# Softmax mixture layer: f16 hi/lo dispatch and combine parts turned by DMA, values read by VectorE, and another order on TensorE and ScalarE

## The chip, the core and the metric

The kernel runs on one NeuronCore of a Trainium2 chip. A core has a TensorE (PE in the profile, its weight loads PEld), a VectorE (DVE), a ScalarE (ACT), a GpSimd (POOL), a SyncE (SP) that here only issues DMAs, and 16 DMA engines. The metric is the device time of one execution in microseconds, less being better.

## The reference, cut to what matters

The input x has the shape (16, 512, 256). There are two layers, each followed by a residual sum and a layer norm: an attention with a sigmoid in the place of a softmax (16 heads of 16), and a soft mixture of 16 experts with 16 slots each.

```
x_norm = layernorm(x) * ln_w + ln_b
q = l2norm(heads(x_norm @ Wq));  k = l2norm(heads(x_norm @ Wk));  v = heads(x @ Wv)
modulation = sigmoid((q k^T - 0.29514) * 15) * (q gq)[:, None] * (k gk)[None, :]
x = layernorm(x + (modulation @ v) @ Wo + bo)

xn = layernorm(x) * gamma + beta
logits = einsum('bnd,des->bnes', l2norm(xn) * scale, l2norm(mu))
dispatch = softmax(logits, axis=n);  combine = softmax(logits, axis=(e, s))
slot_in  = einsum('bnd,bnes->besd', xn, dispatch)
slot_out = gelu(slot_in @ w1 + b1) @ w2 + b2
x = layernorm(x + einsum('besd,bnes->bnd', slot_out, combine))
```

## The kernel before, in words

A chunk is 128 rows (tokens); a batch is four chunks, and there are 64 chunks. The first and long part is a software pipeline over slots s = -10 to 75. In slot s every engine runs its part of `slot(i, s)`, for different chunks: c = s + 8 is loaded and normalised, s + 7 projected to values and queries/keys, s + 6 gets its bias and its sums of squares, s + 5 its normalised q and k, s + 4 is stacked by a DMA transpose; s itself is a quarter of a batch of attention; s - 4 gets the output projection and the residual, s - 5 the second norm, s - 6 the logits of the mixture, s - 7 their transposes. j = s mod 4 says which quarter. The softmax exponentials of batch b run at j = 2 two batches later, and its dispatch and combine at j = 3, 0, 1, 3 behind that. Slots 16 to 47 are a hardware loop of four turns of eight slots (`slots`, L234); the others are written out. Each engine's order within a slot is written by hand; there is no planner. Engines meet in counting semaphores, and each engine works strictly in its own order, SP's DMA issues too.

The work of a slot around the change:

- PE (`slot`, L911): four score units, `scores(i, s, u)` (L711), each two pairs of f16 matmuls into two PSUM banks in turn; each bank waits until ACT's sigmoid has read it. `weighted_sum` (L729) multiplies the sigmoids by the gated values. `project_v` (L773) writes bank f0, `project_qk` (L782), `gates`, one half of the dispatch transposes and `slot_inputs` (L898) share bank f1; output projection, logits, their transposes, the combine transposes and the other half of the dispatch transposes share b0. `misc_may_start` and `b0_emptied` hold the waits for this sharing.
- ACT (`slot`, L590): eight sigmoids of 128x1024 (L576), between them the copies of the transposed logits (L616), the squares (L627), the values (L638), the gates (L646), the slot inputs (L651), the f16 part of the dispatch (L604, L659) and half of the combine weights (L601). At j = 2 the exponentials (L673, L677) with a table load before and after.
- DVE (`slot`, L1261): the norms, the bias of q and k (L1101), the shift of the values (L1093), z and its two f16 parts (L1078 to L1088), sums of squares (L1109), the logits' scaling (L1234), a clamp (L1113), then normalised q and k (L1119) and their parts, the residual y (L1167) and the second norm up to its clamp of xss (L1203) and f16 parts (L1216). `normalise_dispatch` (L1251) scales the dispatch weights, `split_dispatch` (L1219) makes their low part, `copy_combine` (L1237) copies the other half of the combine weights.
- POOL (`slot`, L511): `output_norm`, `input_norm` (which gives rstd, L489), `key_gates`, then rn, the power -1/2 of 32 sums of a row (L529, recorded at L465), the bias sum (L536) and xrn (L544).
- SP (`slot`, L420): the transposing DMAs of xn (L416), of the stack (L400) and of z (L408), the loads of x, the store of x1 (L442) and of the combine weights (L449).

At slot 66 `load_experts` (L374) issues the expert weights. Behind the last slot a second block runs the expert layers for all batches at once (L1389 to L1481), stores the slots' outputs to DRAM through a ring of four buffers, and then goes through the 16 batches: loads of x1, combine weights and slot outputs, an f32 matmul by the combine weights (L1427), the residual, a norm and the store of the output.

Three of the waits that the prediction speaks of:

```
dve.wait_ge(rstd_ready, per_slot(i, c + 1))      # L1077, before z
pool.wait_ge(sums_clamped, per_slot(i, c + 1))   # L526, before rn
pool.wait_ge(xss_clamped, per_slot(i, c + 1))    # L540, before xrn
```

## Time and profile before

| | |
|---|---|
| median of three runs | 1101.02 us (1093.42 to 1103.37) |
| the profiled execution | 1098.3 us, its span 1096.1 us |
| mean granted TensorE clock | 0.925 |
| PE busy | 900.1 us (82%), 5780 matmuls |
| DVE busy | 761.1 us (69%) |
| ACT busy | 750.8 us (68%), of it the sigmoids 496.6 |
| POOL busy | 725.6 us (66%), of it rn 362.9 |
| bytes moved by DMA | 124.40 MB, mean 113 GB/s |

The profile gives busy time by engine, groups of instructions by source line, waits (who waited for whom, in total), and instructions in order of time. Times are us from the span's start, the mean of a group in ns. The attention's slots take from about 80 to 900 us, their drain up to 976, the experts up to 1011, and the combining to the end. The PE busy time is of overlapping matmuls, so it overstates PE.

### The profile page before, as it was taken

Reading aid. Unit: us, or ns where it says so; the run is one execution under the profiler, and the core shown is the slowest. Engines: PE = TensorE matmul, PEld = TensorE weight load, DVE = VectorE, ACT = ScalarE, POOL = GpSimd, SP = SyncE. Lnnn points to the kernel's source line nnn. Section 1 sums busy time; section 2 is a strip of 40 time slices with the busy share of each in tenths; the row PEclk is TensorE's granted clock in tenths of the full one; section 3 lists DMA queues with packets and bytes.
Section 4 is the critical chain, followed back from the end, with each engine's and each line's share of the span. In section 5 each row is a group of like instructions: output and inputs, shape, how many; then the busy total and the mean of one; then the engine's idle time right before and its main releaser. Section 6 shows DMA issues by size and latency. Waiting matters only on the chain. (4 is left out here: it accounts for less than half of the span.)

```text
span 1096.1 us, 20221 instructions
## 1 busy us (share of the span) xinstructions
PE 900.1 (82%) x5780; PEld 390.6 (36%) x5780; DVE 761.1 (69%) x2417; ACT 750.8 (68%) x1112; POOL 725.6 (66%) x1016
## 2 busy tenths in 40 slices
PE   5478988899898889888988998989898972564974
PEld 2222232333333334333333333333332321442863
DVE  6666777878778777878786778787875451523876
ACT  1368768888888788878886888887879861130334
POOL 3888888888888788878786878887883321200232
PEclk8579999999999999999999999999999986687998
DMA  4345344444454344434443444554343119135895
GB/s 109 76 97 97 75 99 88 87 97 102 101 109 99 79 106 108 98 76 108 95 99 74 101 96 96 113 104 98 87 102 78 53 39 264 48 114 195 286 383 201
DMA packets 276643, 124.40 MB, mean 113 GB/s; under 512 B 214225, under 2 KB 274385, under 8 KB 276433
## 3 DMA queue, kind: packets, MB, share of 16 engines
q1 hardware_dynamic: 265776, 113.90, 43.1%
q10 hardware_dynamic: 10784, 9.58, 2.7%
q8 instruction: 30, 0.49, 0.2%
q14 instruction: 53, 0.43, 0.1%
HBM read 43.75 MB, written 29.36 MB: 67 GB/s over the span
## 5 line engine op out<-in xcount | busy, mean ns | idle before, releaser
L576 ACT ACTIVATE res<-score 128x1024 f32<-128x1024 f32 x512 | 496.6, 1036 | 118.7 <-PE score L724 118.5
L465 POOL TENSOR_TENSOR rn<-sums,minus_half 128x32 f32<-128x32 f32 x64 | 362.9, 5671 | 74.5 <-DVE sums L1113 74.4
L741 PE MATMUL coll_ps<-res,vpad 128*32 128x512 f32 x2048 | 268.8, 604 | 1.1 <-DVE coll L1159 1.0
L724 PE MATMUL score<-stack 64*128 64x512 f16 x1024 | 174.8, 395 | 48.8 <-ACT res L576 45.2
L465 POOL TENSOR_TENSOR xrn<-xss,minus_half 128x1 f32<-128x1 f32 x64 | 43.5, 680 | 109.9 <-DVE xss L1203 109.9
L724 PEld LDWEIGHTS score<-stack 64*128 64x128 f16 x1024 | 39.3, 94 | 215.7 <-ACT res L576 162.3
L769 PE MATMUL f<-wqk_hi,zT 128*128 128x512 f16 x256 | 92.9, 405 | 4.8 <-DVE disp L1224 2.0
L1465 POOL TENSOR_TENSOR orstd<-ovar,minus_half 128x4 f32<-128x4 f32 x16 | 16.5, 1031 | 113.4 <-DVE ovar L1501 103.6
L1447 ACT ACTIVATE res<-qk,oshift,orstd 128x256 f32<-128x256 f32 x64 | 33.2, 589 | 63.4 <-POOL oshift L1468 40.2
L769 PE MATMUL f<-wv_hi,zT 128*128 128x272 f16 x256 | 64.6, 314 | 13.9 <-DMA zT<-z_parts 11.8
L1078 DVE TENSOR_SCALAR z<-xs,mv,rstd 128x256 f32<-128x256 f32 x64 | 26.4, 413 | 67.8 <-POOL rstd L465 67.7
L741 PEld LDWEIGHTS coll_ps<-res,vpad 128*32 128x32 f32 x2048 | 44.8, 108 | 75.3 <-issue 60.1
L818 PE MATMUL b<-wo,coll 128*128 128x256 f32 x240 | 66.5, 399 | 0.6 <-DVE logit L1234 0.6
L1167 DVE TENSOR_TENSOR y<-b,xr 128x256 f32<-128x256 f32 x60 | 25.2, 421 | 56.1 <-PE b L818 56.0
L818 PEld LDWEIGHTS b<-wo,coll 128*128 128x128 f32 x240 | 41.7, 189 | 45.0 <-issue 36.9
L769 PE MATMUL b<-mu_hi,xnT 128*128 128x256 f16 x232 | 53.8, 297 | 4.5 <-DMA xnT<-xn_parts 4.3
L769 PE MATMUL f<-wqk_lo,zT 128*128 128x512 f16 x128 | 51.8, 405 | 0.0
L536 POOL TENSOR_TENSOR xr<-xr,bo_all 128x256 f32<-128x256 f32 x64 | 50.9, 795 | 0.0
L906 PE MATMUL f<-disp,xn_parts 128*128 128x256 f16 x384 | 50.4, 294 | 0.0
L769 PEld LDWEIGHTS f<-wqk_hi,zT 128*128 128x128 f16 x256 | 26.1, 102 | 62.9 <-issue 25.1
L1129 DVE TENSOR_TENSOR hl<-qn,hl 128x512 f16<-128x512 f32 x64 | 44.3, 692 | 5.0 <-ACT hl L584 2.9
L1182 DVE TENSOR_SCALAR x<-y,ymv,yrstd 128x256 f32<-128x256 f32 x64 | 26.2, 410 | 30.6 <-POOL yrstd L465 30.6
(201 smaller groups left out, 1841.1 us busy)
## 6 DMA issues: line engine op xcount, KB each, us to landing
xs<-in_L_attn_x_dram SPq DMA_DIRECT2D x64, 128.0 KB, 3.0
xr<-in_L_attn_x_dram SPq DMA_DIRECT2D x64, 128.0 KB, 2.3
x_scratch<-x SPq DMA_DIRECT2D x64, 128.0 KB, 2.1
combine_scratch<-combT SPq DMA_DIRECT2D x32, 256.0 KB, 2.5
out_dram<-res ACTq DMA_DIRECT2D x16, 512.0 KB, 5.3
slot_out_scratch<-res SPq DMA_DIRECT2D x32, 128.0 KB
coll<-slot_out_scratch SPq DMA_DIRECT2D x16, 256.0 KB, 7.4
logit<-x_scratch SPq DMA_DIRECT2D x6, 512.0 KB, 5.5
```

Of the source, the lines that this page charges most:

```text
L465: return nc.gpsimd.tensor_tensor(dst, src, minus_half[:, 0:n], ALU.pow)
L536: nc.gpsimd.tensor_tensor(xr[:, c % 4, :], xr[:, c % 4, :], bo_all[:], ALU.add)\
L576: nc.scalar.activation(res[:, u, 2 * t:2 * t + 2, :], score_ps[t][:, :, :], ACT.Sigmoid, bias=-THRESH * SHARP, scale=SHARP).then_inc(sig_d ...
L724: last = nc.tensor.matmul(score_ps[t][:, odd, :], stack[rows, b % 2, 1, pair, k * P:(k + 1) * P], stack[rows, b % 2, 0, pair, :], start=Tr ...
L741: last = nc.tensor.matmul(coll_ps[32 * q:32 * q + 32, :], vpad[:, b % 2, k, pair, HD * odd:HD * odd + 2 * HD], res[:, 2 * (w // 2) + q // ...
L769: last = nc.tensor.matmul(dst, a[:, k, :], w[:, k, :], start=(k == 0 and n == 0), stop=(k == KC - 1 and n == 2))
L818: last = nc.tensor.matmul(wo_bank(c), coll[:, b % 2, k, j * P:(j + 1) * P], wo[:, k, :], start=(k == 0), stop=(k == KC - 1))
L906: last = nc.tensor.matmul(f1[:, k * ES:(k + 1) * ES], xn_parts[:, b % 2, t, x_part, k * P:(k + 1) * P], disp[:, w_part, t, :], start=(t == ...
L1078: nc.vector.tensor_scalar(z[:], xs[:, c % 4, :], mv[:, c % 4, 0:1], rstd[:, c % 4:c % 4 + 1], ALU.subtract, ALU.mult).then_inc(z_ready, 1)
L1129: nc.vector.tensor_tensor(hl[:, c % 2, :, 3, :], heads(qn[:, :]), hl[:, c % 2, :, 0, :], ALU.subtract)\
L1182: nc.vector.tensor_scalar(x1[:, c % 2, :], y[:, c % 2, :], ymv[:, c % 2, 0:1], rs, ALU.subtract, ALU.mult)\
L1447: nc.scalar.activation(out_sb[:, b % 2, t, :], y2[:, b % 2, t, :], ACT.Identity, scale=orstd[:, b % 2, t:t + 1], bias=oshift[:, b % 2, 1, ...
```

## The change

The dispatch weights are no longer transposed by PE and copied by ACT. `normalise_dispatch` writes them as two f16 parts (high, and the remainder) on DVE, and one transposing DMA turns both parts of a batch at j = 0. `slot_inputs` waits for that DMA. The combine weights are split by DVE into two f16 parts (`split_combine`, at j = 0), turned by one transposing DMA at j = 1 and stored by one DMA at j = 2, with the same bytes as before. The slot outputs are stored as two f16 parts too, made by ACT and a second DVE pass; the last matmul of the kernel is three f16 matmuls instead of one f32. The values are read from PSUM by DVE in the pass that shifts them, and ACT's copy goes; the mean is taken times rstd by POOL (mean_v), and the key gates are scaled by sd_v. On PE, ACT and DVE the order within a slot is another. The buffer of qk has two places instead of four.

```
@@ slot on SP
-                    half, b = j // 2, s // TC - 3
-                    if j in (1, 3) and batch_ok(b):
-                        sp.wait_ge(combT_copied, per_batch(i, 2 * b + half + 1, 2))
-                        dst = comb_dram[bass.ds(per_batch(i, b), 1), :, :, half * 2 * P:(half + 1) * 2 * P]
-                        sp.dma_start(dst.rearrange("b p k n -> (b p) k n"),
-                                     combT[:, half, :].rearrange("p (k n) -> p k n", k=KC))\
-                            .then_inc(comb_stored[half], 16)
+                    b = s // TC - 3
+                    if j == 0 and batch_ok(b):
+                        sp.wait_ge(disp_split, 4 * b + 4)
+                        if b >= 1:
+
+                            sp.wait_ge(slot_ready, b)
+                        sp.dma_start_transpose(disp[:, :, :, :, :].rearrange("p a k t n -> p (a k t) n"),
+                                               disp_es[:, :, :, :].rearrange("p a k t -> p (a k t)")).then_inc(disp_turned, 16)
+                    if j == 1 and batch_ok(b):
+                        sp.wait_ge(comb_split, 2 * b + 2)
+                        if b >= 1:
+
+                            sp.wait_ge(comb_stored, 16 * b)
+                        sp.dma_start_transpose(combT[:].rearrange("p (a n) -> p a n", n=P),
+                                               comb_parts[:, :, :, :].rearrange("p t a n -> p (t a n)")).then_inc(comb_turned, 16)
+                    if j == 2 and batch_ok(b):
+                        sp.wait_ge(comb_turned, 16 * (b + 1))
+                        sp.dma_start(comb_dram[b], combT[:]).then_inc(comb_stored, 16)
@@ input_norm on POOL
+                    nc.gpsimd.tensor_tensor(sd_v[:, k], var_eps[:, k], rstd[:, k], ALU.mult).then_inc(sd_ready, 1)
                     if c >= 4:
-                        pool.wait_ge(v_copied, per_slot(i, c - 3))
-                    nc.gpsimd.tensor_tensor(sd_v[:, k], var_eps[:, k], rstd[:, k], ALU.mult).then_inc(sd_ready, 1)
+                        pool.wait_ge(v_shifted, per_slot(i, c - 3))
+                    nc.gpsimd.tensor_tensor(mean_v[:, k], mv[:, c % 4, 0:1], rstd[:, k], ALU.mult).then_inc(mean_ready, 1)
@@ slot on ACT
                     if attn:
                         sigmoid(i, s, 0)
-                    b = s // TC - 3
-                    if j == 1 and batch_ok(b):
-                        act.wait_ge(combT_ready, per_batch(i, 2 * b + 1, 2))
-                        if b >= 1:
-                            act.wait_ge(comb_stored[0], per_batch(i, 16 * b, 16))
-                        nc.scalar.activation(combT[:, 0, :], b0[:, :], ACT.Copy).then_inc(combT_copied, 1)
-                    if j == 0 and batch_ok(b):
-                        act.wait_ge(disp_ready, per_batch(i, 2 * b + 2, 2))
-                        nc.scalar.activation(disp[:, 0, 2:4, :], b0[:, :].rearrange("p (t n) -> p t n", t=2), ACT.Copy)\
-                            .then_inc(disp_copied, 1)
-
-                    if attn and j != 3:
-                        sigmoid(i, s, 1)
...
-
-                    if attn:
-                        sigmoid(i, s, 2)
-                    c = s + 7
-                    if chunk_ok(c):
-                        act.wait_ge(v_ready, per_slot(i, c + 1))
-                        act.wait_ge(sd_ready, per_slot(i, c + 1))
-                        if c >= 4:
-                            act.wait_ge(v_gated, per_slot(i, c - 3))
-                        nc.scalar.activation(v_raw[:, c % 4, :], f0[:, 0:D + H], ACT.Copy, scale=sd_v[:, c % 4:c % 4 + 1])\
-                            .then_inc(v_copied, 1)
...
-                    b = s // TC - 2
-                    if batch_ok(b) and j == 3:
-                        act.wait_ge(disp_ready, per_batch(i, 2 * b + 1, 2))
-                        if b >= 1:
-                            act.wait_ge(slot_ready, per_batch(i, b))
-                        nc.scalar.activation(disp[:, 0, 0:2, :], f1[:, :].rearrange("p (t n) -> p t n", t=2), ACT.Copy)\
-                            .then_inc(disp_copied, 1)
-
+                    if attn:
+                        sigmoid(i, s, 2)
@@ project_v on PE
-                        pe.wait_ge(v_copied, per_slot(i, c))
+                        pe.wait_ge(v_shifted, per_slot(i, c))
@@ slot_inputs on PE
-                    pe.wait_ge(disp_split, per_batch(i, 2 * b + 2, 2))
+                    pe.wait_ge(disp_turned, per_batch(i, 16 * (b + 1), 16))
@@ slot on PE
+                    def project_and_logits():
+                        if chunk_ok(s + 7):
+                            project_v(i, s + 7)
+                        if chunk_ok(s - 6):
+                            logits(i, s - 6)
+
                     if attn:
                         scores(i, s, 0)
-                    if j in (1, 3) and batch_ok(b - 3):
-                        transpose_combine(i, s, b - 3, j // 2)
-                    if j == 0 and batch_ok(b - 3):
-                        transpose_dispatch(i, s, b - 3, 1)
                     if chunk_ok(s - 1):
                         weighted_sum(i, s - 1, 2)
-
-                    if attn and j != 3:
-                        scores(i, s, 1)
-                    if chunk_ok(s - 1):
                         weighted_sum(i, s - 1, 3)
                     if chunk_ok(s - 6) or chunk_ok(s - 7):
                         transpose_logits(i, s)
-
-                    if attn and j != 3:
-                        scores(i, s, 2)
-                    if attn and j == 3:
+                    if j == 3:
+                        project_and_logits()
+
+                    if attn:
                         scores(i, s, 1)
-                    if chunk_ok(s + 7):
-                        project_v(i, s + 7)
-                    if chunk_ok(s - 6):
-                        logits(i, s - 6)
-                    if attn and j == 3:
-                        scores(i, s, 2)
                     if attn and j in (0, 2):
                         gates(i, s)
                     if j == 1 and batch_ok(b - 3):
                         slot_inputs(i, s, b - 3)
-                    if j == 3 and batch_ok(b - 2):
-                        transpose_dispatch(i, s, b - 2, 0)
+                    if j in (0, 2):
+                        project_and_logits()
+                    if chunk_ok(s + 7) and j == 3:
+                        project_qk(i, s, s + 7)
+
+                    if attn:
+                        scores(i, s, 2)
+                    if j == 1:
+                        project_and_logits()
                     if attn:
                         weighted_sum(i, s, 0)
+                    if chunk_ok(s + 7) and j in (0, 2):
+                        project_qk(i, s, s + 7)
 
                     if attn:
                         scores(i, s, 3)
-                    if chunk_ok(s + 7) and j != 3:
+                    if chunk_ok(s + 7) and j == 1:
                         project_qk(i, s, s + 7)
                     if attn:
                         weighted_sum(i, s, 1)
-                    if chunk_ok(s + 7) and j == 3:
-                        project_qk(i, s, s + 7)
                     if chunk_ok(s - 4):
                         output_projection(i, s - 4)
@@ shift_values on DVE
-                    dve.wait_ge(v_copied, per_slot(i, c + 1))
-                    nc.vector.scalar_tensor_tensor(out=v_raw[:, c % 4, 0:D], in0=wv_sum[:], scalar=mv[:, c % 4, 0:1],
-                                                   in1=v_raw[:, c % 4, 0:D], op0=ALU.mult, op1=ALU.add).then_inc(v_shifted, 1)
+                    dve.wait_ge(v_ready, per_slot(i, c + 1))
+                    dve.wait_ge(mean_ready, per_slot(i, c + 1))
+                    if c == 0:
+                        dve.wait_ge(wv_zero, 1)
+                        dve.wait_ge(wv_split, 3)
+                    if c >= 4:
+                        dve.wait_ge(v_gated, per_slot(i, c - 3))
+                    nc.vector.scalar_tensor_tensor(out=v_raw[:, c % 4, :], in0=wv_sum[:], scalar=mean_v[:, c % 4:c % 4 + 1],
+                                                   in1=f0[:, 0:D + H], op0=ALU.mult, op1=ALU.add).then_inc(v_shifted, 1)
@@ split_combine and normalise_dispatch on DVE
+                def split_combine(i, b):
+
+                    dve.wait_ge(soft_exp, per_batch(i, 6 * b + TC, 6))
                     if b >= 1:
-                        dve.wait_ge(comb_stored[1], per_batch(i, 16 * b, 16))
-                    nc.vector.tensor_copy(combT[:, 1, :], b0[:, :]).then_inc(combT_copied, 1)
+                        dve.wait_ge(comb_turned, per_batch(i, 16 * b, 16))
+                    nc.vector.tensor_scalar(comb_parts[:, :, 0, :], logit[:, b % 2, :, :], W_SCALE, None, ALU.mult).then_inc(comb_split, 1)
+                    dve.wait_ge(comb_split, per_batch(i, 2 * b + 1, 2))
+                    nc.vector.scalar_tensor_tensor(out=comb_parts[:, :, 1, :], in0=logit[:, b % 2, :, :], scalar=W_SCALE,
+                                                   in1=comb_parts[:, :, 0, :], op0=ALU.mult, op1=ALU.subtract).then_inc(comb_split, 1)
...
-                    nc.vector.reciprocal(esum[:, b % 2, :], esum[:, b % 2, :]).then_inc(soft_post, 1)
-                    dve.wait_ge(soft_post, per_batch(i, 4 * b + 1, 4))
+                    nc.vector.reciprocal(esum[:, b % 2, :], esum[:, b % 2, :]).then_inc(esum_ready, 1)
+                    dve.wait_ge(esum_ready, per_batch(i, 2 * b + 1, 2))
+                    nc.vector.tensor_scalar(esum[:, b % 2, :], esum[:, b % 2, :], W_SCALE, None, ALU.mult).then_inc(esum_ready, 1)
+                    nc.vector.reciprocal(crec[:, bass.ds(per_batch(i, TC * b, TC), TC)], csum[:, b % 2, :]).then_inc(crec_ready, 1)
+                    dve.wait_ge(esum_ready, per_batch(i, 2 * b + 2, 2))
+                    if b >= 1:
+                        dve.wait_ge(disp_turned, per_batch(i, 16 * b, 16))
                     for k in range(KC):
-                        nc.vector.tensor_scalar(logitT[:, b % 2, k, :], logitT[:, b % 2, k, :], esum[:, b % 2, k:k + 1],
-                                                W_SCALE, ALU.mult, ALU.mult).then_inc(soft_post, 1)
-                    nc.vector.reciprocal(crec[:, bass.ds(per_batch(i, TC * b, TC), TC)], csum[:, b % 2, :]).then_inc(soft_post, 1)
+                        nc.vector.tensor_scalar(disp_es[:, 0, k, :], logitT[:, b % 2, k, :], esum[:, b % 2, k:k + 1], None, ALU.mult)\
+                            .then_inc(disp_split, 1)
+                    for k in range(KC):
+                        dve.wait_ge(disp_split, per_batch(i, 4 * b + k + 1, 4))
+                        nc.vector.scalar_tensor_tensor(out=disp_es[:, 1, k, :], in0=logitT[:, b % 2, k, :], scalar=esum[:, b % 2, k:k + 1],
+                                                       in1=disp_es[:, 0, k, :], op0=ALU.mult, op1=ALU.subtract).then_inc(disp_split, 1)
@@ slot on DVE
-                    if j == 3 and batch_ok(b - 3):
-                        copy_combine(i, b - 3)
...
-                    if j == 3 and batch_ok(b - 2):
-                        split_dispatch(i, b - 2, 0)
+                    if j == 0 and batch_ok(b - 3):
+                        split_combine(i, b - 3)
@@ combine on PE, second block
-                            last = nc.tensor.matmul(out_ps[b % 2][t][:, 0:D], comb_in(b)[:, k, t * P:(t + 1) * P],
-                                                    so_sb[:, b % RING, k, :],
-                                                    start=(k == 0), stop=(k == KC - 1))
+                            for n, (c_part, s_part) in enumerate(((0, 0), (0, 1), (1, 0))):
+                                last = nc.tensor.matmul(out_ps[b % 2][t][:, 0:D], comb_in(b)[:, t, c_part, k, :],
+                                                        so_sb[:, b % RING, k, s_part, :], start=(k == 0 and n == 0),
+                                                        stop=(k == KC - 1 and n == 2))
@@ the slot outputs, ACT and DVE, second block
+                def split_first(e):
+                    act.wait_ge(so_done, e + 1)
+                    if e >= 4:
+                        act.wait_ge(so_stored[e % 4], 16 * M * (e // 4))
+                    nc.scalar.activation(slot_out[:, e % 4, :, 0, :], slot_sum[e % 2], ACT.Copy, scale=SO_SCALE).then_inc(so_hi, 1)
...
+                def split_second(e):
+                    dve.wait_ge(so_hi, e + 1)
+                    nc.vector.scalar_tensor_tensor(out=slot_out[:, e % 4, :, 1, :], in0=slot_sum[e % 2], scalar=SO_SCALE,
+                                                   in1=slot_out[:, e % 4, :, 0, :], op0=ALU.mult, op1=ALU.subtract).then_inc(so_split, 1)
+
                 for e in range(E):
                     dve.wait_ge(so_ready, e + 1)
-                    if e >= 4:
-                        dve.wait_ge(so_stored[e % 4], 16 * M * (e // 4))
-                    nc.vector.tensor_tensor(slot_out[:, e % 4, :, :], so_ps[e % 4].rearrange("p (m d) -> p m d", m=M),
+                    if e >= 2:
+                        dve.wait_ge(so_split, e - 1)
+                    nc.vector.tensor_tensor(slot_sum[e % 2], so_ps[e % 4].rearrange("p (m d) -> p m d", m=M),
                                             b2_all[:, e, :].unsqueeze(1).broadcast_to([P, M, D]), ALU.add).then_inc(so_done, 1)
+                    if e >= 1:
+                        split_second(e - 1)
+                split_second(E - 1)
```

## Rows read from the trace of the kernel before

**Rows 1.** Stage, us, busy PE, PEld, DVE, ACT, POOL; clock, DMA share, GB/s.

```profile
150.00:836.00 686.00, 621.31 (x4251) 245.50 (x4253) 539.01 (x1698) 557.42 (x808) 554.42 (x758) 0.98 0.44 96
...
898.00:976.00 78.00, 35.44 (x178) 26.23 (x178) 26.67 (x86) 16.33 (x42) 14.78 (x37) 0.69 0.44 122
...
1011.00:1096.00 85.00, 58.96 (x256) 49.16 (x256) 58.76 (x239) 33.18 (x64) 23.02 (x48) 0.90 0.82 284
```

**Rows 2.** Waits, 150 to 836 us: us in total, times, longest.

```profile
ACT res L576 <- PE score L724: 97.7, 69, 2.7
...
DVE y L1167 <- PE b L818: 41.6, 24, 3.1
...
DVE z L1078 <- POOL rstd L465: 39.6, 41, 1.8
...
POOL xrn L465 <- DVE xss L1203: 29.6, 29, 5.3
```

**Rows 3.** POOL in order of time, starts of rn: start us, us, instruction.

```profile
124.02 5.82 POOL L465 TENSOR_TENSOR rn<-sums,minus_half 128x32 f32<-128x32 f32 x1 [0.81 <-DVE sums L1113]
...
187.33 5.44 POOL L465 TENSOR_TENSOR rn<-sums,minus_half 128x32 f32<-128x32 f32 x1 [1.09 <-DVE sums L1113]
...
358.09 5.44 POOL L465 TENSOR_TENSOR rn<-sums,minus_half 128x32 f32<-128x32 f32 x1 [1.83 <-DVE sums L1113]
...
374.24 5.82 POOL L465 TENSOR_TENSOR rn<-sums,minus_half 128x32 f32<-128x32 f32 x1 [1.71 <-DVE sums L1113]
...
806.82 5.82 POOL L465 TENSOR_TENSOR rn<-sums,minus_half 128x32 f32<-128x32 f32 x1 [1.02 <-DVE sums L1113]
```

**Rows 4.** POOL in order of time, from one rn to the next.

```profile
427.80 5.82 POOL L465 TENSOR_TENSOR rn<-sums,minus_half 128x32 f32<-128x32 f32 x1 [1.09 <-DVE sums L1113]
...
434.28 0.73 POOL L465 TENSOR_TENSOR xrn<-xss,minus_half 128x1 f32<-128x1 f32 x1
...
437.58 0.55 POOL L465 TENSOR_TENSOR rstd<-var_eps,minus_half 128x1 f32<-128x1 f32 x1
...
440.54 5.82 POOL L465 TENSOR_TENSOR rn<-sums,minus_half 128x32 f32<-128x32 f32 x1 [1.09 <-DVE sums L1113]
```

**Rows 5.** PE in order of time, the slot inputs of a batch.

```profile
328.42 2.78 PE L906 MATMUL f<-disp,xn_parts 128*128 128x256 f16 x24
```

**Rows 6.** DVE in order of time, in three slots.

```profile
330.99 0.48 DVE L1234 TENSOR_SCALAR_CACHE_REDUCE logit<-b,xrn 128x256 f32<-128x256 f32 x1
...
430.91 0.42 DVE L1167 TENSOR_TENSOR y<-b,xr 128x256 f32<-128x256 f32 x1 [0.53 <-PE b L818]
...
432.53 0.15 DVE L1203 TENSOR_SCALAR xss<-xss 128x1 f32<-128x1 f32 x1
...
588.55 0.43 DVE L1068 BATCH_NORM_STATS2 bn<-xs 128x6 f32<-128x256 f32 x1 [2.83 <-issue]
```

**Rows 7.** DVE groups, 150 to 836 us: busy us, mean ns | idle.

```profile
L1119 DVE TENSOR_TENSOR qn<-qk,rn 128x512 f32<-128x512 f32 x51 | 34.8, 683 | 0.0
...
L1257 DVE TENSOR_SCALAR logitT<-logitT,esum 128x512 f32<-128x512 f32 x24 | 10.6, 482 | 0.4
...
L1242 DVE COPY combT<-b 128x512 f32<-128x512 f32 x12 | 8.2, 682 | 0.0
```

**Rows 8.** ACT and POOL groups, 150 to 836 us.

```profile
L638 ACT ACTIVATE v_raw<-f,sd_v 128x272 f32<-128x272 f32 x49 | 25.4, 519 | 0.0
...
L493 POOL TENSOR_TENSOR sd_v<-var_eps,rstd 128x1 f32<-128x1 f32 x48 | 9.9, 207 | 4.1 <-POOL rstd L465 0.6
```

**Rows 9.** DMA issues: count, median us from issue to landing.

```profile
stack<-hl SPq DMA_TRANSPOSE x64, 4.4
```

**Rows 10.** Drain, DVE and PE in order of time: the last batch's dispatch.

```profile
965.07 0.88 DVE L1257 TENSOR_SCALAR logitT<-logitT,esum 128x512 f32<-128x512 f32 x2
...
969.89 4.50 PE L906 MATMUL f<-disp,xn_parts 128*128 128x256 f16 x24
```

**Rows 11.** The chain that ended last, expert stage: start us, us, what.

```profile
994.92 5.64 DMA slot_out_scratch<-res
```

164 lines of the change are left out of this document (61 added, 103 removed).

## The prediction

> **What bounds the kernel now.** I read the busy time by stage first [rows 1]. Between 150 and 836 us no engine is full: PE 621 of 686 us (matmul time, which overlaps), ACT 557, POOL 554, DVE 539. So the bound is a circle of waits, and the waits come next [rows 2]. ACT waits 97.7 us for scores, which looks like the PE order being at fault. But DVE waits 39.6 us for POOL's rstd, in 41 slots, and POOL waits only 29.6 us for xss. The third view, POOL in order of time, shows the circle. One turn runs from the key and query norm rn at 427.80 to the next at 440.54 [rows 4]: 12.74 us, with no wait for xss in it. POOL does rn (5.82), the bias sum, xrn, the output norm and the input norm up to 438.13, in its written order. DVE then takes the rstd, normalises z, splits it, sums squares, scales logits and clamps, and the clamp lets the next rn go 2.41 us later. POOL's own key gates lie inside those 2.41 us.
>
> How near to that circle are the slots? From 124.02 to 187.33, five slots, a slot takes 63.31/5 = 12.66 us [rows 3]: that is the circle alone. From 187.33 to 806.82, 46 slots, it takes 619.49/46 = 13.47. The excess is 0.81 x 46 = 37 us, and this is all that a better order can win there; it is not ACT's 97.7 us. Part of the 37 is the edge of the hardware loop: one turn takes 16.15 us (358.09 to 374.24), and at such an edge DVE stands 2.83 us for "issue" [rows 3, 6]. There are three edges, 8.5 us that stay. About 29 us are within reach.
>
> **The change, part by part.**
>
> *Off ACT.* The value copy goes, 0.519 us in each slot [rows 8], and per batch of four slots two dispatch copies and one combine copy, which I size by the f32 copy of the same 512 columns on DVE, 0.68 each [rows 7]. That is 4.1 us of a batch of 52, but ACT is not in the circle, so it is worth nothing by itself. It lets ACT and PE run ahead and catch up after an edge, and it counts fully only in the last six slots, where rn is over.
>
> *Off PE.* Sixteen f32 transposes of a batch go. PE is no bound; the same holds.
>
> *On DVE*, per batch. Gone: the combine copy 0.68, two dispatch residues (0.68 each, by the two-input pass L1119) and the two scalings in place at 0.482 [rows 7]: 3.0 us. New: two scalings with f16 output (2 x 0.48), two residues at 512 columns (2 x 0.69), a small scaling of esum (0.1), the split of 1024 columns. I double the 512-column rows for the last: 0.8 to 0.96 for the first part and 1.2 to 1.4 for the second. Sum 4.5 to 4.8. The value shift stays one pass a slot and reads PSUM now. So DVE gains 1.5 to 1.8 us per batch, from 41 to some 43 of 52. What counts is where. In the slot with j = 0 the combine split (2.2 us) stands behind the clamp. There POOL is ready for xss 6.5 us after rn's start (434.28 less 427.80), and DVE has xss 4.9 us after it (432.68), 0.5 of which it waited for y [rows 4, 6]: 4.9 - 0.5 + 2.2 = 6.6 against 6.5. The residue that stood ahead of the rstd wait in this slot is gone. In the slot with j = 3 two residues and the small scaling, 1.5 us, are new ahead of the rstd wait, and copy_combine, 0.7, has gone from there: 0.8 more, where DVE now has a mean wait of 39.6/41 = 0.97 us to spend [rows 2]. Together I charge 0.2 us per batch.
>
> *New order on PE.* With j = 1 the logits come behind slot_inputs and score unit 2. Now slot_inputs starts at 328.42, right behind the logits, and takes 2.78, and DVE reads the logits at 330.99 [rows 5, 6]. Moved behind slot_inputs and a score unit (I allow 0.4) the logits end at 328.42 + 0.2 + 2.8 + 0.4 = 331.8, 0.8 after DVE wants them. PE can be ahead of this, and need not be: bounds 0 and 0.8 per batch, I take 0.7, since slot_inputs waits for DVE's qk bias at the slot's start. With j = 3 project_v and logits come ahead of score unit 1 and wait for DVE's shift and for xnT; in these slots ACT is late from the exponentials, and this is the cover: without it, unit 1 and the four units' work behind it would stand for 1 to 2 us.
>
> *Waits added.* project_v now waits for DVE (v_shifted) instead of ACT; queued behind it on PE are logits and the next score unit. DVE's shift is early in its slot, some 1.5 us in, before the rstd it would wait for anyway. On POOL a mean_v per slot (0.207 as sd_v [rows 8]) lies in the 2.41 us, beside 1.2 us of key gates: nothing, between 0 and 0.2.
>
> *SP and DMA.* Per batch two more transposes as large as the stack's (4.4 us to landing [rows 9]) and one store for two. SP issues them behind the x1 store, where it waits long for DVE afterwards. The DMA share is 0.44 [rows 1]; the stack is four of these a batch and the eight quarter-sized ones two more, so 6 become 8. I take no cost; bounds 0 and 2 us a batch, were xnT to land behind one.
>
> *Sum for the 46 slots.* The circle 12.66, plus 0.9 per batch, is 12.88 a slot; x 46 = 592.5, plus edges 8.5 = 601. Against 619.5: **19 us less**. The last six slots: two batches' ends of ACT copies and smaller gaps, **4 us less**.
>
> *The ends.* In the drain the last batch goes: scaling at 965.07, slot_inputs at 969.89 to 974.39 [rows 10]. New: two scalings and two residues 965.2 to 967.7, transpose 4.4 us, 972.1, then the same 4.5 us: 976.6, 2.2 later; and with j = 1 the logits of the last chunk stand behind slot_inputs, which there runs at a mean granted clock of 0.69 [rows 1], 1 more. **+3 us**. In the expert stage a ring of four stores turns at 5.64 us a landing [rows 11]. An ACT copy and a second DVE pass (0.7 each) come in, the add leaves the ring: +0.7 to +1.4 a turn, four turns: **+4 us**. In the combining stage three f16 matmuls take the place of an f32 one, but PE is busy 59 of 85 us and the DMA engines 0.82 [rows 1], and the bytes are the same: 0, bounds -3 and +2.
>
> Total -19 - 4 + 3 + 4 = -16. The profiled execution took 1098.3 us (span 1096.1), so 1082; it lies 2.7 under the shown median of 1101.0 (1093.4 to 1103.4), which adds up to 2.7. **Forecast 1084 us.**
>
> **A rule against it.** POOL's rn takes 5.44 us in some slots and 5.82 in others [rows 3], with the same operands, so something stretches it by 0.38. The Trainium skill, SBUF — State Buffer, section "SBUF: two separate sides", says that VectorE in a two-port mode, or with two SBUF inputs, and GpSimd hold a shared port pair as an exclusive lock for a whole instruction. By that rule rn would shut DVE's new two-input passes out to its end. The trace agrees in part only: qn, with two SBUF inputs, takes its mean 0.683 us in the middle of rn's time. What it would do here is the first rival.
>
> **Rivals.**
> *Slower: POOL's circle is stretched by DVE.* Three new residue passes per batch read two SBUF operands; two f16 scalings are fast ones. If each residue holds POOL's chain up by its own length (0.69, 0.69, 1.3), a batch takes 2.7 us more, 11.5 batches 31 us: 1084 + 31 = 1115. For it: rn's two lengths. Against: the shift no longer reads values from SBUF, in every slot. It decides from 2.4 us per batch up (1112). Chance 0.12.
> *Same: the wait moves.* DVE lacks logits (j = 1) or qk squares, or PE, held by v_shifted and xnT ahead of scores, starves ACT. Then slots stay at 13.3 outside the edges; of the 19 us some 5 remain, and with the ends -5 - 4 + 7 the time is 1096 to 1099. Chance 0.28. For it: three engines within 20% of full, and 97.7 us of ACT's waits that say PE's order is never free.
> *More: the whole excess goes, edges too*, since ACT and PE now have slack of over 1 us a slot: -37 - 4 + 4 = -37: 1064. Chance 0.07.
> *No effect*, because the circle is tight already: refuted by 12.66 against 13.47, and inside "same".
>
> **Numbers.** Forecast 0.53, same 0.28, slower 0.12, more 0.07. A measurement of this kernel tells about 1% (11 us) from no change. Faster by over 1% (under 1090): most of 0.53, and 0.07: 0.59. Within 1%: 0.29. Slower: 0.12. The range takes the larger gain in and reaches past "same" with a slow draw: 1064 to 1106; what is left out is mostly the slower case. The forecast's own range is 1074 to 1092.
>
> **What would show it.** rn starts 12.8 to 12.9 us apart, the time POOL waits for xss under 10 us (now 29.6), DVE's wait for y (41.6) nearly gone, ACT's wait for scores still there at half or more, since it is a consequence. Wrong steps: rn above 5.82, DVE waiting for logits over 10 us, sums waiting for sqg, xnT landing later than 2.4 us. slot_inputs' end some 3 us after the drain's logits for the drain, and a longer span from the first hidden layer to the first combining for the experts. It is wrong altogether if the slots sit under 12.5 us: then POOL's turn was not the bound.

## The result and the profile after

The changed kernel takes 1133.06 us (median of four, 1132.5 to 1135.78), the kernel before beside it 1100.45: a ratio of 1.031, 95% interval 1.028 to 1.033. Forecast were 1084 and a range of 1064 to 1106. The profiled execution took 1132.92 us, its span 1131.1.

The stages first, with the columns of [rows 1]; the first line is the stretch of [rows 1]:

```profile
150.00:836.00 686.00, 581.81 (x3898) 211.67 (x3897) 535.88 (x1664) 511.29 (x697) 547.80 (x786) 0.95 0.52 110
848.00:1012.00 164.00, 95.06 (x570) 40.66 (x566) 70.64 (x222) 76.89 (x124) 42.32 (x92) 0.75 0.48 118
1012.00:1051.00 39.00, 18.91 (x128) 10.84 (x128) 21.07 (x33) 14.49 (x26) 0.00 (x0) 0.79 0.59 197
1051.00:1131.00 80.00, 47.55 (x384) 38.34 (x384) 58.86 (x239) 33.19 (x64) 23.04 (x48) 0.88 0.85 298
```

In the slots every engine is less busy than in [rows 1] for the same 686 us (ACT 511 for 557, PE 582 for 621), POOL and DVE too, although each slot has more of their work: the loss is standing time. By rn's starts, chunks 16 to 63 take 848.10 - 189.90 = 658.2 us, before 818.04 - 187.33 = 630.7: 27.5 of the 35 us of the spans. The way in is 2.6 longer. From there to the first hidden layer it is 164.4 for 158.8 (+5.6), the experts 39.1 for 37.6 (+1.5), the combining 79.6 for 81.7 (-2.1).

The waits of the changed kernel, 150 to 836 us (us in total, times, longest), beside [rows 2]:

```profile
ACT res L594 <- PE score L712: 122.5, 111, 2.2
POOL rn L481 <- DVE sums L1061: 100.1, 50, 4.4
...
DVE z L1020 <- POOL rstd L481: 39.5, 38, 1.8
...
DVE y L1115 <- PE b L804: 35.3, 23, 1.8
DVE sums L1057 <- ACT sqg L632: 34.6, 12, 3.2
PE b L755 <- ACT logitT L621: 32.8, 12, 2.9
...
PE f L755 <- DVE v_raw L1041: 25.2, 32, 2.8
```

The wait for xss of [rows 2] is gone, as forecast; the wait for y, forecast to be nearly gone, is 35.3 of 41.6. New are the waits of DVE for the squares and of PE for the logitT copy, twelve times each, once a batch; "sums waiting for sqg" was among the prediction's signs of a wrong step. PE's wait for v_raw (DVE's shift) is new too, since the values were ACT's to read; its long ones, some 1.7 us, are in the same slots. rn's own wait was 61.2 in the kernel before. POOL in order of time, one batch of rn:

```profile
514.66 5.82 POOL L481 TENSOR_TENSOR rn<-sums,minus_half 128x32 f32<-128x32 f32 x1 [1.59 <-DVE sums L1061]
...
527.52 5.44 POOL L481 TENSOR_TENSOR rn<-sums,minus_half 128x32 f32<-128x32 f32 x1 [1.09 <-DVE sums L1061]
...
544.27 5.82 POOL L481 TENSOR_TENSOR rn<-sums,minus_half 128x32 f32<-128x32 f32 x1 [4.38 <-DVE sums L1061]
...
557.07 5.82 POOL L481 TENSOR_TENSOR rn<-sums,minus_half 128x32 f32<-128x32 f32 x1 [1.09 <-DVE sums L1061]
```

Two of the turns take 12.86 and 12.80 us, as forecast; the one between them takes 16.75, and its rn waits 4.38. That is the slot with j = 3. All engines in order of time in such a slot:

```profile
590.57 0.29 PE L755 MATMUL f<-wv_hi,zT 128*128 128x272 f16 x1 [1.72 <-DVE v_raw L1041]
...
590.62 1.28 ACT L594 ACT_TABLE_LOAD   x1
...
591.91 1.94 ACT L594 ACTIVATE res<-score 128x1024 f32<-128x1024 f32 x2
...
592.71 1.41 DVE L1207 SCALAR_TENSOR_TENSOR disp_es<-logitT,esum,disp_es 128x512 f16<-128x512 f32 x2
592.92 0.94 POOL L481 TENSOR_TENSOR rstd<-var_eps,minus_half 128x1 f32<-128x1 f32 x1
593.74 0.39 ACT L621 ACTIVATE logitT<-b 128x256 f32<-128x256 f32 x1
...
594.27 0.27 PE L755 MATMUL b<-mu_hi,xnT 128*128 128x256 f16 x1 [2.83 <-ACT logitT L621]
...
595.32 1.04 PE L712 MATMUL score<-stack 64*128 64x512 f16 x4
...
595.97 1.94 ACT L594 ACTIVATE res<-score 128x1024 f32<-128x1024 f32 x2 [1.84 <-PE score L712]
...
597.79 0.63 ACT L632 ACTIVATE sqg<-qk 128x512 f32<-128x512 f32 x1
...
598.45 0.69 DVE L1057 TENSOR_REDUCE sums<-sqg 128x32 f32<-128x512 f32 x1 [2.84 <-ACT sqg L632]
...
599.71 5.82 POOL L481 TENSOR_TENSOR rn<-sums,minus_half 128x32 f32<-128x32 f32 x1 [4.02 <-DVE sums L1061]
```

Read it from the end. rn waits for the sums, they for the squares, which ACT does behind sigmoid 1. That waited for score unit 1, which PE now has behind the logits. The logits wait for the copy of the transposed logits (they share bank b0), which ACT has behind sigmoid 0, late from the exponentials and two table loads. So the chain to rn runs through ACT and PE, twice. Ahead of it PE had stood 1.72 us for DVE's shift.

The granted clock of TensorE falls in these slots. Between 588.85 and 594.27 PE worked for 0.9 us only, and then the clock, the third column from the right, went from 1.00 to 0.50, its lower level (1.2 GHz), and back:

```profile
592.00:594.00 2.00, 0.00 (x0) 0.00 (x0) 2.00 (x4) 2.00 (x3) 1.84 (x4) 1.00 1.14 212
594.00:596.00 2.00, 1.73 (x10) 0.70 (x10) 1.54 (x5) 0.16 (x2) 1.53 (x5) 0.66 0.34 78
596.00:598.00 2.00, 2.00 (x7) 0.62 (x6) 0.00 (x0) 2.00 (x3) 0.00 (x0) 0.50 0.32 66
598.00:600.00 2.00, 2.00 (x15) 0.39 (x13) 1.55 (x5) 1.36 (x3) 0.29 (x1) 0.98 0.46 131
```

There score unit 1 took 1.04 us, and unit 2 behind it, at 598.54, took 0.61. Over 150 to 836 us the clock is 0.95, before 0.98 [rows 1]. It does not order the times by itself: the runs e1 and e4 below are faster than the changed kernel at 0.94.

### The profile page after: what moved, and what is told of

The parts are those of the page before. It is cut to its first block and busy times, and to the rows that moved or that the text cites. A ratio compares the mean times of both kernels' runs of the same rounds, so it can differ in the third digit from the quotient of the medians.

```text
span 1131.1 us, 19960 instructions
## 1 busy us (share of the span) xinstructions
PE 861.4 (76%) x5652; PEld 343.3 (30%) x5652; DVE 792.5 (70%) x2465; ACT 722.3 (64%) x1016; POOL 737.7 (65%) x1080
## 5 line engine op out<-in xcount | busy, mean ns | idle before, releaser
L729 PE MATMUL coll_ps<-res,vpad 128*32 128x512 f32 x2048 | 262.8, 608 | 1.1 <-issue 0.6
L712 PE MATMUL score<-stack 64*128 64x512 f16 x1024 | 170.0, 402 | 19.0 <-ACT res L594 17.5
L755 PE MATMUL f<-wqk_hi,zT 128*128 128x512 f16 x256 | 101.8, 442 | 0.0
L755 PE MATMUL f<-wv_hi,zT 128*128 128x272 f16 x256 | 58.7, 292 | 47.4 <-DVE v_raw L1041 44.0
L712 PEld LDWEIGHTS score<-stack 64*128 64x128 f16 x1024 | 32.4, 95 | 136.5 <-ACT res L594 90.6
L1057 DVE TENSOR_REDUCE sums<-sqg 128x32 f32<-128x512 f32 x64 | 43.6, 681 | 38.9 <-ACT sqg L632 38.9
L1402 ACT ACTIVATE res<-hl,oshift,orstd 128x256 f32<-128x256 f32 x64 | 33.2, 589 | 51.6 <-POOL oshift L1423 29.8
L755 PE MATMUL f<-wqk_lo,zT 128*128 128x512 f16 x128 | 56.5, 442 | 0.0
L849 PEld LDWEIGHTS f<-disp,xn_parts 128*128 128x128 f16 x384 | 40.0, 108 | 47.0 <-DVE qk L1049 16.7
L632 ACT ACTIVATE sqg<-qk 128x512 f32<-128x512 f32 x64 | 40.4, 631 | 19.6 <-DVE qk L1049 19.4
```

The lines of the kernel that those rows point to most:

```text
L632: nc.scalar.activation(sqg[:, 0:2 * D], qk[:, c % 2, :], ACT.Square).then_inc(squares_ready, 1)
L712: last = nc.tensor.matmul(score_ps[t][:, odd, :], stack[rows, b % 2, 1, pair, k * P:(k + 1) * P], stack[rows, b % 2, 0, pair, :], start=Tr ...
L729: last = nc.tensor.matmul(coll_ps[32 * q:32 * q + 32, :], vpad[:, b % 2, k, pair, HD * odd:HD * odd + 2 * HD], res[:, 2 * (w // 2) + q // ...
L755: last = nc.tensor.matmul(dst, a[:, k, :], w[:, k, :], start=(k == 0 and n == 0), stop=(k == KC - 1 and n == 2))
L849: last = nc.tensor.matmul(f1[:, k * ES:(k + 1) * ES], xn_parts[:, b % 2, t, x_part, k * P:(k + 1) * P], disp[:, w_part, :, t, :], start=(t ...
L1057: nc.vector.tensor_reduce(sums[:, c % 2, :], heads(sqg[:, :]), AX_X, ALU.add).then_inc(sums_ready, 1)
```

## Experiments

All times are medians of 4 to 10 executions; the kernel before, run beside each, took 1099.6 to 1101.8. Intervals are of the ratio to it.

**What of the j = 3 chain counts.** Three edits of the changed kernel.

```
@@ e1_unit_first, PE slot, j == 3
-  project_and_logits()
   scores(i, s, 1)
+  project_and_logits()
@@ e3_squares_early, ACT slot, j == 3
   sigmoid(i, s, 0)
+  squares()                 # from behind sigmoid 1
@@ e4_copy_first, ACT slot, j == 3
+  copy_logT()               # from behind sigmoid 0
   sigmoid(i, s, 0)
```

> The changed kernel with one step of PE's order put back: at j = 3 score unit 1 stands ahead of project_v and logits again. Theory A (the bank chain: logits wait for ACT's copy of the transposed logits, which stands behind the exponentials and sigmoid unit 0; score unit 1 waits behind the logits, so sigmoid 1, the squares, the sums and POOL's rn come late): the wait of sums for squares falls from 35 us to under 6 us, rn's long wait of 4 us in one slot of four goes to about 1.1, and the time falls by 13 slots x 2.9 = 38 us to 1090 to 1100 us. Theory B (the new DVE passes, the values read by DVE or the transposes are what costs): the time stays over 1120 us. Theory C (project_v's wait for DVE's shift): the wait only moves, 1110 to 1125 us.

> The changed kernel with PE's order untouched; on ACT alone, at j = 3, the squares stand right behind sigmoid unit 0, ahead of the copy of the transposed logits. Logits and score unit 1 then come 0.5 us later still, and ACT goes on waiting for scores. If the circle through POOL's rn is the bound (theory A with the circle), sums no longer wait, and the time falls to 1095 to 1108 us although ACT's wait for scores stays at 120 us or more. If ACT's and PE's own sequence is the bound (rival), it stays at 1125 to 1140 us.

> The changed kernel with PE's order untouched; on ACT alone, at j = 3, the copy of the transposed logits stands ahead of sigmoid unit 0. Theory A: PE's logits no longer wait behind sigmoid 0 (1.9 us less of 2.8), the squares come 1.5 to 1.9 us earlier, and 1095 to 1108 us come out. Theory B: over 1125 us. Theory C: 1115 us or more, since v_shifted is not touched.

Measured: 1122.39 (1.019 [1.016, 1.022]), 1134.47 (1.031 [1.028, 1.035]), 1117.49 (1.013 [1.008, 1.017]). Taking DVE's wait for the squares away changed nothing, though it is gone from the waits of e3_squares_early:

```profile
DVE y L1121 <- PE b L810: 76.7, 26, 5.5
POOL rn L481 <- DVE sums L1067: 65.0, 49, 3.3
...
POOL xrn L481 <- DVE xss L1157: 32.5, 15, 3.4
...
DVE sums L1063 <- ACT sqg L619: 0.8, 1, 0.8
```

rn waits 35 us less, and y (for the output projection, the end of PE's slot) waits 41 us more and xrn behind it 32. The edit also puts the logitT copy behind the squares, and PE's wait for it is 38.2 us for 32.8. PE's stand ahead of unit 1 was a cost of its own; removing it (e1), or the copy's part of it (e4), gave 11 and 16 us. So theory A had the chain but not its worth (1090 to 1108): in e1 y waits 58.7 us for 35.3, and in e4 the 1.7 us for the shift are still there. Theory B is settled by the next run. Theory C's times hold, but its wait is only a part.

**Parts or order.** All new parts, with PE's and ACT's order of before (e5); then the new order in the slots with j = 3 only (e7), and in those with j = 0, 1, 2 only (e8).

```
@@ e5_old_order, PE slot (and ACT's: sigmoid 1 ahead of the logitT copy
@@ if j != 3, sigmoid 2 ahead of the gate and slotT copies)
+  scores(0) weighted_sum(s-1, 2) scores(1)* weighted_sum(s-1, 3) transpose_logits
+  scores(2)* project_v logits gates/slot_inputs weighted_sum(0)
+  scores(3) project_qk* weighted_sum(1) output_projection
+  # * if j == 3: scores(1) behind transpose_logits, scores(2) behind logits,
+  #   project_qk behind weighted_sum(1)
@@ e7_new_j3
+  if j in (3,): new order
+  else: old order
@@ e8_new_but_j3
+  if j in (0, 1, 2): new order
+  else: old order
```

> The changed kernel with the order of PE and ACT of the kernel before in all slots, DVE's order and the parts (f16 dispatch and combine, transposing DMA, values read by DVE) as changed. Its difference to the kernel before is what the parts cost or bring, its difference to the changed kernel what the order costs. Theory A: 1090 to 1105 us, within 1% of the kernel before. Theory B (the parts cost the time): 1120 us or more. A third outcome is possible: with logits and values behind score unit 2 and DVE's shift as the only reader of the values bank, PE waits for v_shifted, 1105 to 1120 us.

> The kernel after with the old order of PE and ScalarE in all slots but those with j = 3, which have the new one (project_v, logits ahead of score unit 1, project_qk ahead of unit 2). Old order everywhere gave 1103, new order everywhere 1133. Theory (the slot with j = 3 holds the loss by itself, because logits wait for the logitT copy behind a late sigmoid): 1125 to 1133. Rival (the loss is spread over all j: everywhere PE's other work stands ahead of score units): 1108 to 1115.

> The kernel after with the new order in the slots with j = 0, 1 and 2 and the old order in those with j = 3: the other half of the run before this one. Theory (j = 3 alone): 1103 to 1106. Rival (spread over all j): 1120 to 1126. If the two parts add up, the excess of this run and of its other half over 1103 sum to 30 us; if they sum to far more or less, the orders of neighbouring slots act on each other.

Measured: 1103.21 (1.0025 [1.0007, 1.0044]), 1116.29 (1.012 [1.009, 1.015]), 1118.3 (1.015 [1.012, 1.017]). The order costs 30 us and the parts some 3 (theory A of e5). Of the 30, 13 lie in the slots with j = 3 and 15 in the others; the halves add up to 28. The theory of j = 3 alone fell, and both times lie within 2 us of the rival's: the loss is spread. In e7 PE stands twice ahead of unit 1 in each slot with j = 3, some 1.8 us for the shift and 1.4 for the copy; no run sets the two apart there.

**Whose order in j = 0 to 2.** ACT's old order on the changed kernel (e12); on e8, the gates and their copy behind unit 2 and sigmoid 2 (e17), and in addition slot_inputs behind unit 2 and the logits ahead (e18).

```
@@ e12_scalar_old, ACT slot, j != 3
+  sigmoid(i, s, 1)          # ahead of the logitT copy
   logitT copy; squares
+  sigmoid(i, s, 2)          # ahead of the gate and slotT copies
@@ e17_gates_behind, PE (ACT's gate copy likewise)
   project_and_logits(); scores(i, s, 2)
+  gates(i, s)               # was ahead of project_and_logits
@@ e18_inputs_behind, j == 1
+  project_and_logits(); scores(i, s, 2); slot_inputs(i, s, b - 3)
```

> The kernel after with ScalarE's order of before (sigmoid 1 ahead of the logitT copy, gate copy and slotT copy behind sigmoid 2 in the slots with j = 0 to 2), PE's new order kept. It tells which engine's new order costs the 30 us. Theory (PE's order): 1128 to 1138. Rival (ScalarE's: the copies ahead of sigmoid 2 wait for PE and let ScalarE stand): 1115 to 1120, the loss in the slots with j = 0 to 2 gone.

> The kernel with the new order in the slots with j = 0, 1, 2 alone (1118, 15 over the old order's 1103), and in its slots with j = 0 and 2 the gates on PE and their copy on ScalarE back behind score unit 2 and sigmoid 2. In that kernel PE waited 48.2 us in 46 instructions for VectorE's qk bias ahead of the gates, with score unit 2 queued behind. Theory (this wait, in front of a score unit, is the loss of these slots): 1106 to 1111. Rival (the loss is the logits and project_v ahead of unit 2, or the slot with j = 1): 1115 to 1120.

> The kernel of the run before this one, and in the slots with j = 1 project_v and logits ahead of score unit 2 and slot_inputs with its copy behind it, so that VectorE has the logits early and unit 2 does not wait for slot_inputs. If the slot with j = 1 (logits behind slot_inputs and unit 2, the one place where the prediction charged 0.7 us a batch) holds a part of the 15 us: 4 to 8 us under the run before this one, near 1103. If not: the same as the run before this one within 2 us.

Measured: 1174.13 (1.069), 1143.45 (1.039), 1163.95 (1.057): all worse than the kernels they start from, and outside every range that was expected. Waits of e12_scalar_old, then of e17_gates_behind:

```profile
ACT res L594 <- PE score L714: 198.0, 164, 3.3
...
PE b L757 <- ACT logitT L623: 48.0, 32, 3.4
...
PEld f L757 <- ACT gate_q L644: 36.0, 16, 2.3
```

```profile
PEld f L799 <- ACT gate_q L649: 32.5, 16, 2.1
...
PE f L799 <- ACT gate_q L649: 26.6, 24, 1.2
```

Putting one unit back makes the bank behind it late: project_qk needs f1, which the gates filled and ACT empties only behind sigmoid 2 (26.6 us of PE's waits in 24 slots; those of its weight loads, 32.5, are the same stands). The two orders fit each other. PE's wait for DVE's qk bias ahead of the gates (17.8 us in e8; the 48.2 of the expectation count a stand with its weight load's) was not worth its length: in e17 PE stands 28.0 us for DVE's shift ahead of project_v instead, 4.2 in e8. What in the slots with j = 0 to 2 costs the 15 us is not settled by these.

**Is ACT's freed time worth anything?** A copy of 256 columns that nothing reads, put where the value copy of before stood, on e5 and on e9 (below). It takes 0.422 us, in each slot.

```
@@ e13_old_order_copy, e14_rstd_copy, ACT slot, behind sigmoid 2
+  nc.scalar.activation(spare[:, :], gamma_all[:, :], ACT.Copy)
```

> Old order of PE and ScalarE (1103), and a copy of 256 columns on ScalarE that nothing needs, at the place where the value copy of before stood in each slot: ScalarE carries the old load again. Prediction's step (work freed on ScalarE is worth nothing while POOL's circle is the bound): 1102 to 1106. Rival (PE and ScalarE make a bound of their own, as long): 46 slots at up to 0.4 us, 1112 to 1122.

> The same useless copy on ScalarE, where POOL's circle has been shortened (old order, rstd early, 1089). By the theory of two circles the one of PE and ScalarE is now the longer, and the copy (about 0.4 us, 46 slots) costs most of its length: 1101 to 1109. If ScalarE's freed work is worth nothing here either: 1088 to 1092, and the 14 us that rstd early gave on this base and not on the kernel before came from elsewhere (PE's transposes).

Measured: 1103.66 (base 1103.21) and 1090.62 (base 1089.09). Nothing, and at most 1.5 of 20 us: the prediction's step stands. The theory that e14 was to test fell: that a second circle, of PE and ACT, was by then the longer, so that the copy costs most of its length (1101 to 1109).

**Is POOL's turn the bound?** rstd is computed right behind yrstd, ahead of the four small operations of the output norm: on the kernel before (e6) and on e5 (e9).

```
@@ POOL slot
   output_norm(i, c)         # now yvar, yrstd
   input_norm(i, s + 8)      # now var_eps, rstd
+  output_norm_rest(i, c)    # v, v, v, r
+  input_norm_rest(i, s + 8) # sd_v (mean_v)
```

> The kernel before, with one edit on POOL: the input norm's rstd is computed right behind the output norm's yrstd, ahead of the four small operations of the output norm that DVE needs late (they take 1.3 us). So DVE's z can start up to 1.3 us earlier in every slot, and DVE waited 0.97 us for it in 41 slots. Theory of the prediction (the circle rn, POOL's chain, rstd, DVE, clamp, rn is the bound alone): 0.8 to 1 us a slot, 46 slots, 37 to 45 us off: 1055 to 1063. Rival (the circle of PE and ACT through scores, logits, qk and values has the same length and sets the end beside it): under 10 us off, 1090 to 1100, and the wait for rstd turns into a wait for squares or y.

> The kernel after with the old order of PE and ScalarE in every slot and POOL's rstd right behind yrstd. By the theory of one circle: 37 to 45 us under the 1103 of the old order alone, 1058 to 1066. By the rival of two circles of equal length: it gains more than the same edit on the kernel before, since ScalarE and PE carry less work here: 1085 to 1095, the first version to beat both kernels.

Measured: 1102.75 (1.0008 [0.9987, 1.003]) and 1089.09 (0.988 [0.985, 0.991]). While the pipe fills, e6 turns in 11.3 to 11.8 us for 12.66 [rows 3]: there POOL's turn is the bound. In the 47 full slots it is at 13.6, where it was at 13.4. So the theory of one circle (1055 to 1063, and 1058 to 1066 for e9) fell, and the rival came near: no gain on the kernel before, and 14 us with the new parts. Its waits, and its order of time around one y:

```profile
DVE y L1179 <- PE b L830: 71.4, 37, 4.4
POOL xrn L465 <- DVE xss L1215: 42.5, 31, 2.4
...
POOL rn L465 <- DVE sums L1125: 35.0, 38, 2.2
...
DVE disp L1236 <- ACT disp L671: 27.8, 12, 2.9
```

```profile
443.08 1.07 PE L753 MATMUL coll_ps<-res,vpad 128*32 128x512 f32 x8
...
444.08 1.13 PE L830 MATMUL b<-wo,coll 128*128 128x256 f32 x4
...
445.25 0.42 DVE L1179 TENSOR_TENSOR y<-b,xr 128x256 f32<-128x256 f32 x1 [3.99 <-PE b L830]
...
447.10 0.73 POOL L465 TENSOR_TENSOR xrn<-xss,minus_half 128x1 f32<-128x1 f32 x1 [1.56 <-DVE xss L1215]
```

The wait for z's rstd (39.6 in [rows 2]) is no longer among them, and the wait for y has gone from 41.6 to 71.4. The output projection is the last in PE's slot, behind score unit 3 and a weighted sum, which wait for sigmoids; y, xss and xrn follow, and POOL has xrn ahead of yrstd and rstd. So a second circle, through PE's list, y, xss and xrn, is about as long as the first. That it is this one is tried next. ACT's work behind sigmoid 2 is not in it (e14).

**Both circles.** On PE the output projection goes ahead of the slot's last weighted sum: on e9 (e11), on the changed kernel with rstd early (e15), on the kernel before with rstd early (e16).

```
@@ PE slot
+  output_projection(i, s - 4)
   weighted_sum(i, s, 1)
-  output_projection(i, s - 4)
```

> Old order of PE and ScalarE, rstd early (1089), and on PE the output projection one place earlier, ahead of the slot's last weighted sum. There DVE waited 85.4 us in 38 slots for the projection, more than for anything else, and POOL waited 46.9 us for xss behind it. Theory of two circles (PE's list of work between two score units is now the longer one): the projection starts 1.0 to 1.3 us earlier where PE stood for sigmoid ahead of the weighted sum; 5 to 15 us off, 1075 to 1084. Rival (the projection waits for DVE's scaled logits anyway, or the score unit behind it is what counts): 1087 to 1091, no change.

> The kernel after, its new order of PE and ScalarE kept, with the two edits that helped on the old order: rstd right behind yrstd on POOL, and the output projection ahead of the slot's last weighted sum. On the old order they took 26 us off (1103 to 1078). If the new order costs its 30 us by chains of its own (PE's logits and project_v behind ScalarE's and VectorE's copies, score units late), which neither edit touches: 1122 to 1132, under 10 us off. If it costs them through POOL's turn, as the prediction's circle would have it: 1100 to 1110.

> The kernel before with the same two edits: what the new parts (no value copy and no dispatch and combine copies on ScalarE, sixteen transposes less on PE) are worth once the circles around them are shorter; with the parts it was 1078. The useless copy on ScalarE cost nothing, so if the parts win it is by PE's transposes and the b0 bank and by what hangs on them. Theory (they free PE): 1088 to 1100. Rival (the parts are worth nothing even here, rstd early was free for another reason): 1073 to 1080.

Measured: **1077.63** (0.979 [0.976, 0.983]), 1100.75 (0.999 [0.998, 1.000]), 1093.93 (0.993 [0.992, 0.995]). Each time lies in the range of its theory, for e15 the second one (through POOL's turn). From e9 to e11, between 150 and 820 us, the waits for y fall from 81 to 36 us and those for xss from 31 to 10. The two edits take 32 us off the new order and 26 off the old; on the new order they were not tried one by one. With them the new parts are worth 1093.9 - 1077.6 = 16 us.

Last, e15 with the logitT copy first at j = 3 (e19, the edit of e4), and the two edits with the new order only for j = 0, 1, 2 (e20).

> The new order with the two edits (1101) and in the slots with j = 3 ScalarE's logitT copy ahead of sigmoid 0. There rn came 16.8 to 17.1 us after the one before it and 11.6 to 13.9 in the three other slots; VectorE stood 3.5 us for the squares, behind sigmoid 1, behind PE's logits, behind this copy. Theory (with the circles shortened the slot with j = 3 is the whole of what is left of the new order's cost, 23 us over the old order's 1078): 1078 to 1088. Rival (the rest of the new order costs too, as without the edits, where this copy gave 16 of 30): 1088 to 1096.

> The two edits with the new order in the slots with j = 0, 1, 2 and the old order in those with j = 3. Old order everywhere: 1078; new everywhere: 1101. Without the edits the slots with j = 0 to 2 held 15 of the 30 us. Theory (that half was paid through POOL's turn and through the late output projection, and is gone with the edits): 1074 to 1083. Rival (PE's work ahead of score units costs by itself): 1088 to 1094.

Measured: **1073.14** (0.974 [0.972, 0.976]) and 1080.55 (0.981 [0.978, 0.984]). With the two edits the new order in j = 0 to 2 costs 3 us (e20 over e11, which their intervals do not tell from nothing) and no longer 15, in j = 3 the other 20, and one copy moved gives 28 us, more than those 20: e20 lies in the range of its theory, e19 5 us under it. The start of rn before the slot with j = 3 and in it, in e15, then in e19:

```profile
508.60 5.44 POOL L481 TENSOR_TENSOR rn<-sums,minus_half 128x32 f32<-128x32 f32 x1 [0.16 <-DVE sums L1073]
...
525.38 5.82 POOL L481 TENSOR_TENSOR rn<-sums,minus_half 128x32 f32<-128x32 f32 x1 [4.42 <-DVE sums L1073]
```

```profile
498.25 5.45 POOL L481 TENSOR_TENSOR rn<-sums,minus_half 128x32 f32<-128x32 f32 x1 [0.16 <-DVE sums L1079]
...
513.05 5.82 POOL L481 TENSOR_TENSOR rn<-sums,minus_half 128x32 f32<-128x32 f32 x1 [2.44 <-DVE sums L1079]
```

The wait of the slot with j = 3 has gone from 4.42 to 2.44 us, and its turn from 16.78 to 14.80: twelve times 2.0, most of the 28 us. The granted clock of 150 to 836 us goes from 0.95 to 0.98 with it. What part of the gain is the clock's, and what part the wait's, no run sets apart. e19 is the fastest version: 2.6% under the kernel before, 5.3% under the changed one, with the new parts and the new order.

## Why the prediction was wrong

Forecast were 1084 us, and it took 1133. The 49 us between fall into two. The new order cost 30 us (1133 less the 1103 of e5) where 0.7 a batch, 8 us, were charged: 22. Without that charge the forecast of the parts was 1076, and e5 took 1103: 27, the gain that did not come.

**The step that failed** is "New order on PE", and in it j = 3: "ACT is late from the exponentials, and this is the cover." It was no cover but the chain. The logits need a bank that the late ACT must empty first, so the stand moves onto score unit 1 and from there through the squares to rn. I charged 0; e7 measured 13 us, 1.1 a batch, and moving the copy alone gave 16 (e4). The mechanism stands in the rows above (PE 2.83, ACT 1.84, DVE 2.84). I had listed project_v's and the logits' waits for VectorE and for xnT, and not the logits' wait for the logitT copy, which is in the code of both kernels. The listed wait for DVE's shift was no cover either: PE stands 1.7 us for it once a batch, ahead of the 2.8 for the copy, and I had put it at nothing.

**j = 1** was charged 0.7 us a batch, and DVE waited 8.0 us in 11 batches for those logits: the size was right. But the slots with j = 0 to 2 together cost 15 us (e8), and nothing was charged for j = 0 and 2. e20 shows that this cost is nearly gone (3 us) once rstd and the output projection come early; which instruction pays it stays open.

**The bound.** "A circle of POOL and DVE" was half of it. 12.66 us is its length (e6 shortens it to 11.3 where the pipe fills), but removing the 39.6 us of rstd waits from the kernel before gained nothing. "29.6 us for xss" and "41.6 for y" were not a sign that these matter less; they were in the second circle, as e11 and e16 show. So the 29 us "within reach" were within reach of no single edit. ACT's 97.7 us of waits were rightly not taken as a gain, and its freed work rightly at nothing (e13, e14). But "the same holds" for PE's freed transposes is not so with the circles shortened: the parts give 16 us there, ACT's time none. In e6 DVE still stands 27.8 us for ACT's dispatch copy, which the new parts do away with; whether the 16 us are this or PE's transposes was not tried apart.

**The other terms.** Parts in the slots: 632.2 us for 630.7 (e5), 1.5 us for the 2.3 of the forecast's 0.2 a batch. That is near, but where a second circle binds as well it does not prove the sizing. DVE's new passes, from the groups of the changed kernel (busy us, mean ns):

```profile
L1207 DVE SCALAR_TENSOR_TENSOR disp_es<-logitT,esum,disp_es 128x512 f16<-128x512 f32 x24 | 16.9, 745 | 0.0
...
L1182 DVE SCALAR_TENSOR_TENSOR comb_parts<-logit,comb_parts 128x1024 f16<-128x1024 f32 x12 | 14.7, 1226 | 0.4
...
L510 POOL TENSOR_TENSOR mean_v<-mv,rstd 128x1 f32<-128x1 f32 x49 | 14.0, 285 | 0.0
```

745 ns for 690 forecast, 1226 for 1200 to 1400, and mean_v 285 for 207. DMA: xnT lands in a median of 2.3 us, 2.4 before, so the two more transposes are free, as forecast. The drain: scaling to slot_inputs was 4.8 us [rows 10]; now, from the timeline,

```profile
999.86 0.88 DVE L1203 TENSOR_SCALAR disp_es<-logitT,esum 128x512 f16<-128x512 f32 x2
```

```profile
1002.09 1.96 SPq L456 DMA_TRANSPOSE disp<-disp_es  x1
```

```profile
1006.51 5.00 PE L849 MATMUL f<-disp,xn_parts 128*128 128x256 f16 x24 [10.88 <-DMA disp<-disp_es]
```

6.65 us, 1.8 more for 2.2 forecast. But the stage as a whole gave +5.6, and the 4 us that the last slots were to win did not come: -4 and +3 against +5.6. It is the parts and not the order that cost here: from the last rn's start to the end it is 283.0 us, in e5 282.3, before 278.1. By which instruction was not followed. Experts +1.5 for +4: ACT, which now writes the first part, waited 12 times for the ring's stores, 11.8 us in all, as DVE did before (14.2). Combining -2.1, inside -3 to +2.

**The rivals.** "Slower" came true in size and not in mechanism. POOL is stretched a little: rn's mean is 5.73 us for 5.64 before, and rstd beside the dispatch residues takes 0.94 for 0.55. All parts together cost 3 us (e5), so this is not the 30. The Trainium skill, SBUF — State Buffer, section "SBUF: two separate sides", has an exclusive lock for a whole instruction there. By it, the two residues (1.41 us) and rstd would follow each other. The trace agrees in part: rstd begins 0.21 us behind the first residue and takes 0.39 us longer than alone, but the second residue starts at 593.4, before rstd ends at 593.86, and takes its usual 0.74. rn is 0.09 longer. This is far from the 2.7 us a batch that the rival priced. The prediction's row against the lock was read a little wrong: qn starts just ahead of rn (427.63 and 427.80). The pass that does run within rn, with two SBUF inputs and at its usual length, is the one behind it:

```profile
429.08 0.69 DVE L1129 TENSOR_TENSOR hl<-qn,hl 128x512 f16<-128x512 f32 x1
```

The "same" case named "PE, held ahead of scores, starves ACT", and that is nearest to what happened; it was given 5 us of gain left, where the loss was open below. The sum of "more" takes 4 us for the ends where the forecast has 3 + 4; with 7 it would be 1067, and nothing hangs on it.
